# Queries and keys stored per head in the order that attention loads them

## The diff under test

In DRAM, q and k each become one array in which every head has 96 rows, in the order that attention holds them: q high, q high, q low, and k high, k low, k high. The projection stores the high part twice and the low part once, so each output block has three stores of 256 KB in place of two; one store now goes to 32 rows in each of four heads. Attention loads a head with two transfers of 96 rows in place of six of 32 rows.

```diff
-                        hi_d, lo_d = (q_hi, q_lo) if o < 4 else (k_hi, k_lo)
-                        n = 8 * (2 * b + s) + o + 1
-                        rows = bass.ds(b * D + (o % 4) * P, P)
+
+                        d, highs, at_low = (q3, (0, 1), 2) if o < 4 else (k3, (0, 2), 1)
+                        n, hn = 8 * (2 * b + s) + o + 1, P // HD
+                        heads = d[bass.ds((b * H + (o % 4) * hn) * 3 * HD, hn * 3 * HD), s * G:(s + 1) * G].rearrange(
+                            "(h r) t -> h r t", r=3 * HD)
                         sp.wait_ge(high, n)
-                        sp.dma_start(hi_d[rows, s * G:(s + 1) * G], f32(out_hi[:, o % 4])).then_inc(stored[o % 4], 16)
+                        for r in highs:
+                            sp.dma_start(heads[:, r * HD:(r + 1) * HD, :], f32(out_hi[:, o % 4])).then_inc(stored[o % 4], 16)
                         sp.wait_ge(low, 4 + NO * (2 * b + s) + o + 1)
-                        sp.dma_start(lo_d[rows, s * G:(s + 1) * G], f32(out_lo[:, o % 4])).then_inc(stored[o % 4], 16)
+                        sp.dma_start(heads[:, at_low * HD:(at_low + 1) * HD, :], f32(out_lo[:, o % 4])).then_inc(stored[o % 4], 16)
...
             def load(i):
-                r, rows = i % RING, slice(i * HD, (i + 1) * HD)
-                for n, (qd, kd) in enumerate(((q_hi, k_hi), (q_hi, k_lo), (q_lo, k_hi))):
-                    sp.dma_start(f32(qs[r][n * HD:(n + 1) * HD, :]), qd[rows, :]).then_inc(loaded[r], 16)
-                    sp.dma_start(f32(ks[r][n * HD:(n + 1) * HD, :]), kd[rows, :]).then_inc(loaded[r], 16)
+                r, rows = i % RING, slice(i * 3 * HD, (i + 1) * 3 * HD)
+                sp.dma_start(f32(qs[r][0:3 * HD, :]), q3[rows, :]).then_inc(loaded[r], 16)
+                sp.dma_start(f32(ks[r][0:3 * HD, :]), k3[rows, :]).then_inc(loaded[r], 16)
```

More of the change, by code:

```diff
@@ L111, in split3, with project @@
     return [(lh, rh), (lh, rl), (ll, rh)]
-def project(nc, xT, w_qkv, q_hi, q_lo, k_hi, k_lo, v_all):
+def project(nc, xT, w_qkv, q3, k3, v_all):
     with ExitStack() as ctx:
@@ L144, in _ @@
             for n in range(4):
-                sp.sem_inc(stored[n], 32)
+                sp.sem_inc(stored[n], 48)
             for n in range(3):
@@ L156, in _ @@
                     for o in range(8):
-                        hi_d, lo_d = (q_hi, q_lo) if o < 4 else (k_hi, k_lo)
-                        n = 8 * (2 * b + s) + o + 1
-                        rows = bass.ds(b * D + (o % 4) * P, P)
+                        d, highs, at_low = (q3, (0, 1), 2) if o < 4 else (k3, (0, 2), 1)
+                        n, hn = 8 * (2 * b + s) + o + 1, P // HD
+                        heads = d[bass.ds((b * H + (o % 4) * hn) * 3 * HD, hn * 3 * HD), s * G:(s + 1) * G].rearrange(
+                            "(h r) t -> h r t", r=3 * HD)
                         sp.wait_ge(high, n)
-                        sp.dma_start(hi_d[rows, s * G:(s + 1) * G], f32(out_hi[:, o % 4])).then_inc(stored[o % 4], 16)
+                        for r in highs:
+                            sp.dma_start(heads[:, r * HD:(r + 1) * HD, :], f32(out_hi[:, o % 4])).then_inc(stored[o % 4], 16)
                         sp.wait_ge(low, 4 + NO * (2 * b + s) + o + 1)
-                        sp.dma_start(lo_d[rows, s * G:(s + 1) * G], f32(out_lo[:, o % 4])).then_inc(stored[o % 4], 16)
+                        sp.dma_start(heads[:, at_low * HD:(at_low + 1) * HD, :], f32(out_lo[:, o % 4])).then_inc(stored[o % 4], 16)
             for n in range(4):
-                sp.wait_ge(stored[n], 32 * (2 * NG + 1))
+                sp.wait_ge(stored[n], 48 * (2 * NG + 1))
         @block.scalar
@@ L179, in _ @@
                         act.wait_ge(made, 2 * NO + NO * g + o + 1)
-                        act.wait_ge(stored[o % 4], 32 * (2 * g + o // 4 + 1))
+                        act.wait_ge(stored[o % 4], 48 * (2 * g + o // 4 + 1))
                         act.activation(out_hi[:, o % 4], acc[:, o % 4], ACT.Copy,
@@ L198, in _ @@
                         dve.wait_ge(high, 8 * g + o + 1)
-                        dve.wait_ge(stored[o % 4], 32 * (2 * g + o // 4 + 1))
+                        dve.wait_ge(stored[o % 4], 48 * (2 * g + o // 4 + 1))
                         dve.scalar_tensor_tensor(out_lo[:, o % 4], acc[:, o % 4], INV_SQRT_HD if o < 4 else 1.0,
@@ L238, in _, with attend @@
                         mm.then_inc(made, 1)
-def attend(nc, q_hi, q_lo, k_hi, k_lo, v_all, attn_T, den, xs_zero):
+def attend(nc, q3, k3, v_all, attn_T, den, xs_zero):
     with ExitStack() as ctx:
@@ L455, in piece @@
                 if n == 0:
-                    pe.wait_ge(loaded[i % RING], 96 * (i // RING + 1))
+                    pe.wait_ge(loaded[i % RING], 32 * (i // RING + 1))
                 if n == 2 and i > 0:
@@ L1476, in build @@
     dram = lambda name, shape: nc.dram_tensor(name, shape, F32, kind="Internal").ap()
-    q_hi, q_lo, k_hi, k_lo = (dram(n, (B * D, S)) for n in ("q_hi", "q_lo", "k_hi", "k_lo"))
+    q3, k3 = (dram(n, (NH * 3 * HD, S)) for n in ("q3", "k3"))
     attn_T, den, rden = dram("attn_T", (B * D, S)), dram("den", (NH, S)), dram("rden", (NH, S))
@@ L1481, in build @@
         v_all = ctx.enter_context(nc.sbuf_tensor("v_all", [P, KB, NH, HD], F32))
-        project(nc, xT, w_qkv, q_hi, q_lo, k_hi, k_lo, v_all)
-        attend(nc, q_hi, q_lo, k_hi, k_lo, v_all, attn_T, den, xs[T:, :])
+        project(nc, xT, w_qkv, q3, k3, v_all)
+        attend(nc, q3, k3, v_all, attn_T, den, xs[T:, :])
     with ExitStack() as ctx:
```

## What the kernel has to compute

```python
qkv = x @ w_qkv                      # x: 2 x 1024 x 512, w_qkv: 512 x 1536
q, k, v = split(qkv)                 # 16 heads of 32
scores = (q / sqrt(32)) @ k.T        # per batch and head, causal mask
attn = softmax(scores)
x = layernorm(x + (attn @ v) @ w_out)
x = layernorm(x + experts(x))        # 32 experts, 4 per token, and a shared one
```

## The kernel as it stood

| what | value |
| --- | --- |
| median of 3 runs | 1311.18 us (1309.2 to 1312.98) |
| profiled execution | 1311.88 us |
| its span | 1310.3 us |
| TensorE busy | 1037.5 us, 79% |
| VectorE busy | 652.7 us, 50% |
| ScalarE busy | 523.4 us, 40% |
| first load of attention issued | 151.68 us |
| first matmul of attention | 163.5 us |
| last transposed score matmul of attention starts | 514.9 us |

### Its profile

How to read it: one execution, slowest core, us unless ns; L and a number is a source line. 1 busy time by engine, 2 the same in 40 slices (tenths; PEclk the granted TensorE clock), 3 DMA queues, 4 the chain that set the end, 5 groups by cost and what they waited for, 6 DMA issues and landing times. The chain is left out here.

```text
span 1310.3 us, 19843 instructions
## 1 busy us (share of the span) xinstructions
PE 1037.5 (79%) x5066; PEld 751.5 (57%) x5067; DVE 652.7 (50%) x1262; ACT 523.4 (40%) x971; POOL 459.1 (35%) x387
## 2 busy tenths in 40 slices
PE   6999699999999997267705987999999999997000
PEld 5777455555555553155503865878778778885000
DVE  3333365565656660265694433444344444444677
ACT  2121014545555454133421423565555565553111
POOL 4000101121111212000044776376764676422774
PEclk9999859999999999587956998999999999999555
DMA  8333562665646543634064978577765676532886
GB/s 308 123 115 119 152 139 84 183 157 165 180 144 183 158 134 100 203 101 118 25 264 176 344 274 321 183 248 251 276 218 202 247 269 243 193 112 94 242 293 220
DMA packets 97603, 247.65 MB, mean 189 GB/s; under 512 B 13264, under 2 KB 13776, under 8 KB 93328
## 3 DMA queue, kind: packets, MB, share of 16 engines
q1 hardware_dynamic: 81696, 161.60, 38.8%
q0 software_dynamic: 15856, 85.47, 18.5%
HBM read 144.92 MB, written 101.97 MB: 188 GB/s over the span
## 5 line engine op out<-in xcount | busy, mean ns | idle before, releaser
L1111 POOL TENSOR_TENSOR expert_w_lo<-w_raw,expert_w_hi 128x3072 fp32r<-128x3072 f32 x31 | 211.2, 6814 | 158.5 <-ACT expert_w_hi L1187 158.4
L443 DVE TENSOR_REDUCE mx<-ps_s 128x1 f32<-128x512 f32 (+3 forms) x384 | 196.6, 553 | 123.5 <-PE ps_s L462 94.7
L402 ACT ACTIVATE probs<-ps_st 128x512 f32<-128x512 f32 (+1 forms) x320 | 156.4, 551 | 163.6 <-PE ps_st L482 163.5
L105 PE MATMUL ps_gu<-expert_w_hi,xT_hi 128*128 (+1 forms) x384 | 153.0, 399 | 5.7 <-POOL expert_w_lo L1111 2.2
L375 POOL TENSOR_SCALAR_AFFINE_SELECT probs<-probs 128x256 f32<-128x256 f32 x128 | 51.2, 406 | 299.5 <-ACT probs L402 297.7
L1264 DVE TENSOR_SCALAR gu<-ps_gu 128x512 f32<-128x512 f32 x96 | 66.3, 691 | 176.1 <-PE ps_gu L105 176.1
L462 PE MATMUL ps_s<-ks,qs 96*128 96x512 f32 (+3 forms) x384 | 142.6, 396 | 14.1 <-DVE mx L435 12.9
L105 PE MATMUL ps_gu<-expert_w_hi,xT_lo 128*128 (+1 forms) x384 | 151.7, 395 | 0.0
L105 PE MATMUL ps_gu<-expert_w_lo,xT_hi 128*128 (+1 forms) x384 | 150.8, 393 | 0.0
L503 PE MATMUL ps_o<-probs,vs 128*64 128x512 f32 (+3 forms) x768 | 146.6, 503 | 0.0
L482 PE MATMUL ps_st<-qs,ks 97*128 97x512 f32 (+3 forms) x384 | 137.1, 395 | 1.3 <-ACT probs L402 1.3
(11 more groups left out here) (190 smaller groups left out, 1809.7 us busy)
## 6 DMA issues: line engine op xcount, KB each, us to landing
w_raw<-in_weights_dram POOLq DMA_DIRECT2D x30, 1536.0 KB, 7.0
xs<-zeros SPq DMA_DIRECT2D x32, 784.0 KB
xt<-xs SPq DMA_DIRECT2D x98, 256.0 KB, 2.8
ys<-y SPq DMA_DIRECT2D x96, 256.0 KB, 2.2
qs<-q_hi SPq DMA_DIRECT2D x64, 128.0 KB, 3.2
ks<-k_hi SPq DMA_DIRECT2D x64, 128.0 KB, 3.4
w_raw<-in_weights_dram SPq DMA_DIRECT2D x3, 1536.0 KB, 16.7
ys<-zeros_e POOLq DMA_DIRECT2D x9, 512.0 KB, 7.4
```

The costliest lines, as they stand in the source:

```text
L105: mm = pe.matmul(out, l, r, start=(first and n == 0), stop=(last and n == len(pairs) - 1))
L402: act.activation(probs[x][k % 3][:, lo:lo + n], ps_st[u % 3][:, 0:n], ACT.Exp).then_inc(exp_done, 1)
L443: dve.tensor_reduce(out, ps_s[n % 3][:, 0:w], AX.X, ALU.max).then_inc(s_taken, 1)
L1111: pool.tensor_tensor(w_lo[:, slot[q]], w_raw[q % RAW][:], f32(w_hi[:, slot[q]]), ALU.subtract).then_inc(w_low, 1)
```

## Timing with the edit

Change in run time: +9.4%.

The changed kernel takes 1433.24 us (median of 4 runs, 1431.8 to 1440.84) where the kernel before takes 1310.88 us: a ratio of 1.0944, 95% interval 1.0903 to 1.0986. It is slower by about 122 us, and far outside the forecast range.

The account below looks back on a forecast made before the run. The prediction took TensorE, and no transfer, to bound the kernel where the change acts. Its terms, 0 us for the projection's stores and 0.5 us gained at attention's start-up, gave 1310.7 us, range 1307 to 1315 us.

Parts of the forecast that it names:

- TensorE sets the pace, and no transfer does: Projection and attention: TensorE is the limit, busy 30.46 of 32 us in later projection groups and 99.61 of 100 in mid-attention.
- the one from bytes to time: Projection: 2 MB more per group lifts the DMA share from 0.35 to 0.53, under 1, so it costs 0 us.
- three stores fit where two did: Projection: a store lands in 2.0 us and its buffer is wanted again after about 10.7 us, so three should fit.
- the value blocks behind them let the queue drain: Projection: four value blocks follow a group's stores and give the queue time to empty; part of the 0 us sum.
- The arithmetic of the bytes: Projection: 2 MB is worth about 5.7 us of all engines; share 0.35 to 0.53, first group 0.70 to 0.88.
- The way to the slower side: Projection's first group: third store meets input loads, scattered rows write slower, output buffers hold ScalarE some 5 us: 1316 us.
- The load half: Attention: four of six load issues per head go, same bytes; 0 to 2 us of start-up can be gained.
- The 0.5 us counted as a gain: Attention start-up: the amount counted from larger, earlier-landing loads, out of a possible 0 to 2 us.

Follow-up runs that it names:

- run 61: Not a run number: 61 counts slow packets, in the kernel before with its two stores per output scattered over four heads, to four separate arrays; 1382.13 us.

## Review

### Why the prediction was wrong

The main cause: each new store has an access pattern of 4 heads x 32 rows, with the four heads outermost, and only four of the 16 DMA engines carried it. The projection's stores went at a nearly constant 102 GB/s at a DMA share (the mean busy share of the 16 engines) of 0.26, with four packets in flight at a time, so 25.2 MB took about 247 us, where before the stage had some 134 us from its first store to attention's first load (18.15 to 151.68 us). The projection ended 121 us later, and the kernel went from 1310.88 to 1433.24 us. That the outermost count is the cause was shown by changing it alone: with the same number of stores and bytes to the same rows, but 32 rows outermost and the four heads inside (the weight columns reordered on the host to match), the kernel took 1311.32 us (ratio to before 0.9997, 0.9987 to 1.0007). With each store cut into two of two heads, the heads outermost, it took 1677.21 us by one run, at a share of 0.13 and 51 GB/s.

The Trainium skill, DMA: Bandwidth & Descriptors, section "Why a DMA increments its semaphore by 16 and not by 1", says how many engines a transfer gets: the largest number up to 16 that divides the size of the slowest dimension of both access patterns, and from the hardware queues always the lowest-numbered ones. By that rule a slowest dimension of 4 gets four engines, one of 2 two and one of 32 sixteen; the traces agree with four (0.26 of 16, four packets in flight) and two (0.13 of 16, two in flight), and with 32 rows outermost sixteen or more packets are in flight for 71% of the time in which any is. That it is the same few each time agrees with shares that stay at 0.26 and 0.13 while stores wait without a gap; which ones they are no run here shows.

Point by point:

- "TensorE sets the pace, and no transfer does" was right of the kernel before and wrong of the kernel after: in the changed projection ScalarE waited 171 us for stores, and TensorE was busy for 21.85 us of 32 where it had been for 30.46.
- The step that failed is the one from bytes to time, whose term for the projection was 0 us and came to 120.9 us. The forecast sized the new stores by the rate and the landing time of the old ones, which all 16 engines carry, and concluded that three stores fit where two did and that the value blocks behind them let the queue drain. At 102 GB/s a store of 256 KB needs 2.6 us, so the three of an output need 7.7 us, where an output comes every 2.7 us, and the 24 stores of a group need 62 us, where TensorE needs 32 us for the group. In the trace of the change the first stores of the last three groups are issued at 76.28, 138.71 and 199.84 us, some 62 us apart, so nothing drains. A share summed over 16 engines says nothing on stores that four of them must carry.
- The arithmetic of the bytes itself was right, for stores that use all engines: with a third plain store added to the kernel before, from 76 to 108 us the share was 0.53 as forecast, the stores landed in 2.3 to 2.4 us, and the kernel took 1310.82 us (ratio 0.9994, 0.9985 to 1.0004). The added store is not the cause by itself. With only four engines at work it is the larger part of the loss: without it, with two stores in the same pattern to the same rows, the kernel took 1349.7 us by one run, 38 us over before by the spans; the third store adds the other 84 us.
- The way to the slower side that was named, scattered rows that write more slowly in the first group for 5 us, had the right object and the right chain (the four output buffers held ScalarE, and with it TensorE), but the wrong reason and size: the same rows, as scattered, cost nothing when 32 of them stand outermost, and the loss recurs in every group, where the forecast had it in the first alone.
- The load half was judged rightly: two loads per head in place of six changed no time that can be seen. With 32 rows outermost in the stores and the new loads kept, the DMA share from 160 to 180 us fell from 1.04 to 0.69, and the kernel took 1311.32 us, where the kernel with a third plain store and the old six loads took 1310.82 us. The first matmul of attention still waits 12.9 us for VectorE's filling of constants, and TensorE is still busy for 99.61 of 100 us in the middle of attention. The 0.5 us counted as a gain is smaller than the interval of the measurement.

### What to carry to other kernels

When a change gives a transfer a new access pattern, read the outermost count of the pattern before its bytes: a DRAM side of 4 x 32 rows is not a plain 128 rows, even where bytes and row length are the same. A DMA share that stands still at a low value while engines wait for transfers (0.26, 0.13) was here the sign of few engines in use, and long issues on the queue (0.33 us grown to 2.31 us; 0.55 us in the run with 32 rows outermost, where the same number of stores held nothing up) came with it. If the layout must be split, put the larger count outermost; here that took a reordering of weight columns and no work on the chip.

### What the hardware showed that was not expected

- The rate of four busy engines depended on where the rows lay: with two scattered stores per output to four separate arrays it was 86 GB/s and the kernel took 1382.13 us; with the high and low rows of a head within the same 96 rows, in one array each for q and k, it was 102 GB/s and 1349.7 us. The share was 0.26 in both, and the median packet took 84 ns in both; in the slower run 61 of 1339 packets took over 200 ns. The cause stays open.
- Six stores per output with two engines gave 51 GB/s and three with four 102 GB/s, so about 25.5 GB/s for each engine, whatever the number of transfers, for rows laid out as in the change.
- Scatter by itself was nearly free at this scale: with 32 rows outermost and the four heads inside, 384 KB apart, stores landed in 2.4 us, a later group still ran at 197 GB/s, as with three plain stores, and attention's first load was issued at 150.28 us.
